# A step of the attention begins with half of its own weighing, and the last step but one is finished ahead of the last scores

## The chip, the cores and the metric

One core of a Trainium2 chip runs the whole program in one launch. The metric is the device time of that core in microseconds (us). Five engines work side by side and meet at semaphores: PE (TensorE, matrix products), DVE (VectorE), ACT (ScalarE), POOL (GpSimd) and SP (SyncE, which here only issues transfers).

## The reference

A network of two graph layers and two mixtures of experts over 6,250 nodes. The change lies in the first graph layer, an attention over 100,000 edges that are sorted by their target node:

```
a_src = jnp.sum(h * att_src, axis=-1)
a_dst = jnp.sum(h * att_dst, axis=-1)
e = jax.nn.leaky_relu(a_src[src] + a_dst[dst], NEG_SLOPE)
e_max = jax.ops.segment_max(e, dst, num_segments=N)
e_exp = jnp.exp(e - e_max[dst])
denom = jax.ops.segment_sum(e_exp, dst, num_segments=N)
alpha = e_exp / (denom[dst] + 1e-16)
msg = h[src] * alpha[:, :, None]
out = jax.ops.segment_sum(msg, dst, num_segments=N)
```

There are 8 heads of 32 numbers. The kernel sums the weighted rows and the weights together and divides at the end, and in place of the exact maximum it takes a running bound that it corrects by rescaling.

## The kernel before, in words

The edges are cut into 49 steps (`NS`, numbered 0 to 48) of 16 chunks of 128 edges. In `phase_attention` each engine has a program of its own, and the order in which its calls are written is the order in which the engine works; each engine is first in, first out.

- POOL gathers the source rows: 16 indirect transfers a step (L604, tile `room`, also called `msg`), into one of four slots. Slot k mod 4 may be filled again when PE has read step k-4 (`slot_read`).
- SP loads the target numbers of a step (`at_dst_row`, L828) when the scores of two steps before are done, and the rows of resets (L834) when `scan_edges` of two steps before is.
- DVE, for the step whose rows have landed: `scores` (L889, L892), `scan_chunks` (L898, L899: running maxima within chunks), `scan_step` (L905, L907) and `carry_over` (L916 to L922) across chunks, `scan_edges` (L927, L930), `shift_scores` (L937, L940) and `scale_less_one` (L944). The rows of the step before are meanwhile weighted in four quarters by `weigh` (L965), the output tile is rescaled (`rescale`, L974), and the sums are added to it (`add_first`, L948 and L951, once for each of the step's two halves p). `mark_t` (L866) and `take_spread` (L879) prepare steps further on.
- PE turns the scores (`turn_scores`, L1077), carries the ends of chunks (`cross_chunks`, L1081 to L1085; `carry_columns`, L1091), turns the maxima back (`turn_max`, L1097), spreads the scale (`spread_scale`, L1104), and multiplies the weighted rows (`first_half(k, s, p, half)`, L1109: 4 products, of which the trace shows two records each, so x8). Each waits for its quarter by `msg_done`. `spread_scores` (L1059) works three steps ahead.
- ACT computes the weights (`weights`, L1210, L1211), `take_carry` (L1202), and the 0/1 matrices for PE (L1181, L1189).

So body k runs the scores of step k+1 and the weighing of step k. Steps 0 to 43 are a hardware loop whose round holds four bodies; 44 to 48 are written out. `has(n, k)` says that step k+n exists: body 47 is the last that holds scores (those of step 48), and body 48 has only weighing, products and sums. Blocks that run only if a chunk group spans more than two node tiles (`further_windows`) stand behind each body; they wait for the sums added by `add_first`.

Of the kernel before, what the change touches and what calls it, by code (L numbers as in the profile page):

```python
# [62 lines left out]
NS = NCH // SC  # L63
# [44 lines left out]
def two_pairs(nc, eng, mem, body):  # L108

    at = slice(body, body + 2) if isinstance(body, int) else bass.ds(body, 2)  # L110
    _, words = nc.values_load_multi_w_load_instructions(mem.ranges[0:1, at], engines=[eng.engine])
    out = []
    for word in words:
        first = eng.snap((word & FIELD).with_bounds(min_val=0, max_val=NT - 1))
        count = eng.snap(((word >> COUNT_AT) & FIELD).with_bounds(min_val=1, max_val=NT))
        further = eng.snap(((word >> FURTHER_AT) & FURTHER_FIELD).with_bounds(min_val=0, max_val=NB * (NT - 1)))
        out.append((first, count, further))
    return out
# [618 lines left out]
def phase_attention(nc, mem, acc, msg, landed):  # L737
# [5 lines left out]
    LEAD = 3  # L743
    with ExitStack() as ctx:
# [68 lines left out]
        def has(n, k):  # L813
            return not isinstance(k, int) or k + n < NS

        def use_of(s, i):

            return 2 * i + s // 2 + 1
# [28 lines left out]
        def _(dve):  # L847
# [14 lines left out]
            def mark_t(k, p):  # L862
                dve.wait_ge(dst_in[p], 16 * k + 16)
                if not isinstance(k, int) or k > 0:
                    dve.wait_ge(first_spread, 2 * k + (p - 1))
                nc.vector.tensor_scalar(first_t[:, p, :], dst_row[:, p, :], col(mem.node_of, 2 * k + p), None,  # L866
                                        ALU.is_equal).then_inc(first_marked, 1)
# [86 lines left out]
            def add_first(k, p, pairs):  # L954
                dve.wait_ge(first_out, 2 * k + p + 2)
                dve.wait_ge(first_summed, 2 * k + p + 3)
                if p == 0:
                    dve.wait_ge(rescaled, k + 1)
                add_rows(p, k, p, pairs[0]).then_inc(first_out, 1)

            def weigh(k, s, quarter):
                dve.wait_ge(weight_out, k + 1)
                part = msg[:, s, quarter * HC:(quarter + 1) * HC, :].rearrange("p c (h w) -> p (c h) w", w=HW)
                of_part = weight_row[:, quarter * HC * HEADS:(quarter + 1) * HC * HEADS]
                nc.vector.tensor_tensor(part[:, :, 0:HD], part[:, :, 0:HD],  # L965
                                        of_part.unsqueeze(2).to_broadcast([P, HC * HEADS, HD]), ALU.mult).then_inc(msg_done, 1)

            def rescale(k, pairs):
                first, _, further = pairs
                dve.wait_ge(scale_spread, k + 1)  # L970
                dve.wait_ge(first_out, 2 * k + 2)
                dve.wait_ge(more_out, further + 1)
                of_tile = tile_at(acc, first).rearrange("p (h w) -> p h w", w=HW)
                nc.vector.scalar_tensor_tensor(of_tile, ps_r[:, 0:HEADS].unsqueeze(2).to_broadcast([P, HEADS, HW]), 1.0, of_tile,  # L974
                                               op0=ALU.add, op1=ALU.mult).then_inc(rescaled, 1)
# [33 lines left out]
            def body(k, s, i):  # L1009
                nxt = later(1, k, s, i)  # L1010
                pairs = two_pairs(nc, dve, mem, 2 * k)
                if has(1, k):
                    scores(*nxt)
                weigh(k, s, 0)
                if has(1, k):
                    scan_chunks(*nxt)
                if has(2, k):
                    take_spread(k + 2, (s + 2) % SLOTS)
                weigh(k, s, 1)
                if has(LEAD, k):  # L1020
                    ahead = two_pairs(nc, dve, mem, 2 * k + 2 * LEAD)
                    mark_t(k + LEAD, 0)
                if has(1, k):
                    scan_step(*nxt)
                    carry_over(*nxt)
                rescale(k, pairs[0])
                weigh(k, s, 2)
                if has(1, k):
                    scan_edges(*nxt)
                weigh(k, s, 3)  # L1030
                if has(LEAD, k):
                    mark_t(k + LEAD, 1)
                if has(1, k):
                    shift_scores(*nxt)
                    scale_less_one(k + 1)
                add_first(k, 0, pairs[0])
                add_first(k, 1, pairs[1])
                further_windows(k, 0, pairs[0])
                further_windows(k, 1, pairs[1])
                if has(LEAD, k):  # L1040
                    mark_more_t(k + LEAD, 0, ahead[0])
                    mark_more_t(k + LEAD, 1, ahead[1])
# [3 lines left out]
        def _(pe):  # L1046
# [52 lines left out]
            def spread_scale(k):  # L1099
                pe.wait_ge(scale_ready, k + 1)  # L1100
                pe.wait_ge(first_ready, 2 * k + 1)
                if not has(1, k):
                    pe.wait_ge(msg_done, 4 * k + 1)
                nc.tensor.matmul(ps_r[:, 0:HEADS], member[0][0:1, 0, :], scale_1[:, :], start=True, stop=True).then_inc(scale_spread, 1)  # L1104
# [7 lines left out]
            def first_half(k, s, p, half):  # L1112
                if half == 0:
                    pe.wait_ge(first_ready, 2 * k + p + 1)
                    pe.wait_ge(first_out, 2 * k + p + 1)
                    if p == 0:
                        pe.wait_ge(weighted, k + 1)
                pe.wait_ge(msg_done, 4 * k + 2 * p + half + 1)
                ins = products(p, k, s, p, half)
                if half == 1:  # L1120
                    ins.then_inc(first_summed, 1)
# [15 lines left out]
            turn_max(0)  # L1137

            def body(k, s, i):
                if has(1, k):  # L1140
                    turn_scores(k + 1)
                spread_scale(k)
                first_half(k, s, 0, 0)
                pairs = two_pairs(nc, pe, mem, 2 * k)
                if has(1, k):
                    cross_chunks(k + 1)
                first_half(k, s, 0, 1)
                if has(1, k):
                    carry_columns(k + 1)
                if has(LEAD, k):  # L1150
                    ahead = two_pairs(nc, pe, mem, 2 * k + 2 * LEAD)
                first_half(k, s, 1, 0)
                if has(1, k):
                    turn_max(k + 1)
                first_half(k, s, 1, 1)
                further_windows(k, s, 0, pairs[0])
                further_windows(k, s, 1, pairs[1])
                if has(LEAD, k):
                    spread_scores(k + LEAD, ahead, slot_read)
# [1420 lines left out]
```

## Time and profile before

| | |
|---|---|
| median of 3 runs | 3478.21 us (3478.12 to 3484.82) |
| time of the profiled execution | 3475.57 us |
| its span on the core | 3473.8 us |
| mean granted clock of TensorE | 0.864 |
| busy in the span | PE 72%, POOL 55%, DVE 46%, ACT 38% |

The span runs from the first to the last instruction that the profile shows. Shares of busy time are means over stages with different limits: the attention of the change fills about 130 to 1140 us of it, and what it is bound by is read from that stretch alone.

### The profile page before, as it was taken

The numbers are of one execution on the slowest core, as the hardware profiler recorded it, in microseconds if no ns is written. First come the engines' busy times: TensorE is split into PE (matmuls) and PEld (weight loads), VectorE is DVE, ScalarE is ACT, GpSimd is POOL, SyncE is SP. The second block draws the span as 40 slices with busy tenths as digits, with TensorE's granted clock in tenths as the row PEclk, the third lists the DMA queues.
The fourth block names the chain that finished last, engine by engine and source line by source line (L and its number), as shares of the span: only waits on it lengthen the run. The fifth ranks groups of instructions, "written<-read, shape, count | busy, mean of one in ns | idle before, by whom it ended". The sixth has DMA issues, their size and how long they took to land. (4 is left out here: it accounts for less than half of the span.)

```text
span 3473.8 us, 51187 instructions
## 1 busy us (share of the span) xinstructions
PE 2485.0 (72%) x12468; PEld 1984.6 (57%) x12469; DVE 1594.9 (46%) x3496; ACT 1320.6 (38%) x2875; POOL 1894.3 (55%) x2005
## 2 busy tenths in 40 slices
PE   5366666666666437999608888887888878649993
PEld 4244444444444336888507676776767744437772
DVE  5366666666666750111284444444444454621115
ACT  5444444444443324444343323233233224624441
POOL 0577777777775272222117777777777710553331
PEclk9687888887888558999859999999999989769996
DMA  5455555555453352222365555555555410432227
GB/s 154 132 141 146 139 140 146 139 141 145 139 140 93 110 209 88 84 78 83 121 192 160 159 152 159 153 158 158 152 159 158 145 31 2 145 128 86 88 85 252
DMA packets 319925, 459.47 MB, mean 132 GB/s; under 512 B 56729, under 2 KB 213962, under 8 KB 319498
## 3 DMA queue, kind: packets, MB, share of 16 engines
q0 software_dynamic: 94560, 261.75, 25.4%
q1 hardware_dynamic: 212888, 180.18, 17.5%
q10 hardware_dynamic: 12276, 15.62, 1.3%
q14 instruction: 167, 1.37, 0.1%
q8 instruction: 34, 0.56, 0.1%
HBM read 376.96 MB, written 80.39 MB: 132 GB/s over the span
## 5 line engine op out<-in xcount | busy, mean ns | idle before, releaser
L604 POOL DMA_INDIRECT room<-h_table,src_idx x784 | 747.6, 954 | 351.5 <-issue 238.6
L2182 POOL DMA_INDIRECT em_msg<-xn_table,src_idx x784 | 748.4, 955 | 337.7 <-issue 337.7
L1109 PE MATMUL at_ps<-room,at_member 128*128 128x264 f32 x1568 | 489.7, 466 | 70.3 <-DVE room L965 65.3
L2258 PE MATMUL em_pse<-em_We,em_attr_t 128*128 128x256 f32 x1552 | 397.5, 414 | 159.5 <-DVE em_msg L2206 159.5
L2206 DVE TENSOR_TENSOR em_msg<-em_pse,em_msg 128x1024 f32<-128x1024 f32 x196 | 230.8, 1219 | 550.9 <-DMA em_msg<-xn_table,src_idx 550.9
L2311 ACT ACTIVATE em_msg<-em_msg 128x1024 f32<-128x1024 f32 x196 | 207.2, 1057 | 684.5 <-DVE em_msg L2206 677.2
L2258 PEld LDWEIGHTS em_pse<-em_We,em_attr_t 128*128 128x128 f32 x1552 | 312.6, 206 | 228.5 <-DVE em_msg L2206 170.2
L1109 PEld LDWEIGHTS at_ps<-room,at_member 128*128 128x128 f32 x1568 | 337.7, 227 | 151.0 <-DVE room L965 83.8
L2265 PE MATMUL em_psa<-em_msg,em_member 128*128 128x256 f32 x1584 | 359.7, 380 | 3.3 <-DVE acc L2216 3.3
L2265 PEld LDWEIGHTS em_psa<-em_msg,em_member 128*128 128x128 f32 x1584 | 302.1, 191 | 45.1 <-DVE acc L2216 3.7
L1814 POOL DMA_INDIRECT y_table<-room,m0e_dest x104 | 99.7, 959 | 297.3 <-DVE room L1834 290.9
L965 DVE TENSOR_TENSOR room<-room,at_psw 128x1024 f32<-128x1024 f32 x196 | 236.4, 1207 | 0.5 <-issue 0.5
L1181 ACT ACTIVATE at_apart<-iota_row,key_e 128x128 bf16<-128x128 f32 x784 | 233.8, 386 | 0.4 <-issue 0.2
L1814 POOL DMA_INDIRECT y_table<-room,m1e_dest x102 | 97.8, 959 | 224.4 <-DVE room L1834 207.5
L1077 PE MATMUL at_pst<-ident,at_score 128*128 128x128 f32 x49 | 22.4, 458 | 255.1 <-DVE at_score L892 255.1
L1857 PE MATMUL m0e_psh<-room,acc 128*128 128x256 f32 x832 | 189.8, 381 | 3.9 <-issue 3.9
L1867 PE MATMUL m0e_psy<-m0e_w,acc 128*128 128x256 f32 x832 | 188.2, 379 | 0.0
L1893 ACT ACTIVATE acc<-m0e_psh,m_b 128x256 f32<-128x256 f32 x208 | 98.4, 473 | 218.8 <-PE m0e_psh L1857 218.8
L2247 PE MATMUL em_pst<-ident,em_attr 128*128 128x128 f32 x784 | 103.4, 276 | 105.7 <-DMA em_attr<-in_edge_attr_dram 105.7
L1857 PEld LDWEIGHTS m0e_psh<-room,acc 128*128 128x128 f32 x832 | 153.9, 191 | 31.5 <-issue 4.3
L1893 ACT ACTIVATE acc<-m1e_psh,m_b 128x256 f32<-128x256 f32 x204 | 96.6, 473 | 180.3 <-PE m1e_psh L1857 180.3
L1867 PEld LDWEIGHTS m0e_psy<-m0e_w,acc 128*128 128x128 f32 x832 | 154.0, 190 | 18.8
(403 smaller groups left out, 3820.8 us busy)
## 6 DMA issues: line engine op xcount, KB each, us to landing
em_attr<-in_edge_attr_dram SPq DMA_DIRECT2D x97, 512.0 KB, 4.2
room<-x_sorted SPq DMA_DIRECT2D x105, 258.0 KB, 2.7
at_dst_row<-dst_flat SPq DMA_DIRECT2D x98, 256.0 KB, 4.0
room<-h_table,src_idx POOLq DMA_INDIRECT x784
at_resets<-reset_flat SPq DMA_DIRECT2D x784, 8.0 KB
em_msg<-xn_table,src_idx POOLq DMA_INDIRECT x784, 2.8
room<-in_x_dram SPq DMA_DIRECT2D x12, 896.0 KB, 10.1
cn_rows<-y_table SPq DMA_DIRECT2D x5, 1792.0 KB, 10.2
```

Source lines behind the costliest of these rows:

```text
L604: pool.indirect_dma_start(msg[:, s, j, :], None, mem.h_table[:, :], bass.IndirectOffsetOnAxis(ap=mem.src_idx[:, c:c + 1].bitcast(u32), axi ...
L965: nc.vector.tensor_tensor(part[:, :, 0:HD], part[:, :, 0:HD], of_part.unsqueeze(2).to_broadcast([P, HC * HEADS, HD]), ALU.mult).then_inc(m ...
L1109: ins = nc.tensor.matmul(sums[which], member[which][:, j, :], msg[:, s, c, :], start=(j == 0), stop=(j == CB - 1))
L1181: ins = nc.scalar.activation(apart[p][:, j, :], mem.iota_row[:, :], ACT.Abs, bias=col(mem.key_e, b * CB + j), scale=-1.0)
L1814: pool.indirect_dma_start(mem.y_table[:, :], bass.IndirectOffsetOnAxis(ap=dest[:, j:j + 1].bitcast(u32), axis=0), y[:, j, :], None).then_i ...
L1857: ins = nc.tensor.matmul(ps_h[:, (l * HB + b) % 2, 0:EN], W[l][:, e, k, b * P:(b + 1) * P], src_t[:, k, :], start=(k == 0), stop=(k == kb ...
L1867: ins = nc.tensor.matmul(ps_y[:, j % 2, 0:D], hT[hiddens - 1][:, k, j * P:(j + 1) * P], W[hiddens][:, e, k, :], start=(k == 0), stop=(k == ...
L2182: pool.indirect_dma_start(msg[:, s, j, :], None, mem.xn_table[:, :], bass.IndirectOffsetOnAxis(ap=mem.src_idx[:, c:c + 1].bitcast(u32), ax ...
L2206: nc.vector.tensor_tensor(msg[:, s, half, :], ps_e[h][:, :, :], msg[:, s, half, :], ALU.add)\
L2258: ins = nc.tensor.matmul(ps_e[h][:, j, :], attr_t[:, s % 2, c * P:(c + 1) * P], We[:, :], start=True, stop=True)
L2265: ins = nc.tensor.matmul(ps_a[:, bank, 0:D], marks[:, j, :], msg[:, s, j, :], start=(j == 0), stop=(j == CB - 1))
L2311: nc.scalar.activation(msg[:, s, half, :], msg[:, s, half, :], ACT.Relu).then_inc(relu_done, 1)
```

## The change

In every body, DVE now weighs two quarters of step k ahead of the scores of step k+1, and PE multiplies them ahead of the turned scores. The other two quarters stand behind. For k = 47 (`last_but_one`) all four quarters, the rescaling and the first sum stand ahead of the scores, and on PE all 16 products of that step.

```diff
+        def last_but_one(k):
+            return isinstance(k, int) and k == NS - 2
 ...
             def body(k, s, i):                     # DVE
                 nxt = later(1, k, s, i)
                 pairs = two_pairs(nc, dve, mem, 2 * k)
+                weigh(k, s, 0)
+                weigh(k, s, 1)
+                if last_but_one(k):
+                    weigh(k, s, 2)
+                    weigh(k, s, 3)
+                    rescale(k, pairs[0])
+                    add_first(k, 0, pairs[0])
                 if has(1, k):
                     scores(*nxt)
-                weigh(k, s, 0)
+                if not last_but_one(k):
+                    weigh(k, s, 2)
                 if has(1, k):
                     scan_chunks(*nxt)
                 if has(2, k):
                     take_spread(k + 2, (s + 2) % SLOTS)
-                weigh(k, s, 1)
+                if not last_but_one(k):
+                    weigh(k, s, 3)
...
-                rescale(k, pairs[0])
-                weigh(k, s, 2)
+                if not last_but_one(k):
+                    rescale(k, pairs[0])
+                if has(LEAD, k):
+                    mark_t(k + LEAD, 1)
+                if last_but_one(k):
+                    add_first(k, 1, pairs[1])
                 if has(1, k):
                     scan_edges(*nxt)
-                weigh(k, s, 3)
-                if has(LEAD, k):
-                    mark_t(k + LEAD, 1)
+                if not last_but_one(k):
+                    add_first(k, 0, pairs[0])
                 if has(1, k):
                     shift_scores(*nxt)
                     scale_less_one(k + 1)
-                add_first(k, 0, pairs[0])
-                add_first(k, 1, pairs[1])
+                if not last_but_one(k):
+                    add_first(k, 1, pairs[1])
...
             def body(k, s, i):                     # PE
+                spread_scale(k)
+                first_half(k, s, 0, 0)
+                first_half(k, s, 0, 1)
+                pairs = two_pairs(nc, pe, mem, 2 * k)
+                if last_but_one(k):
+                    first_half(k, s, 1, 0)
+                    first_half(k, s, 1, 1)
                 if has(1, k):
                     turn_scores(k + 1)
-                spread_scale(k)
-                first_half(k, s, 0, 0)
-                pairs = two_pairs(nc, pe, mem, 2 * k)
+                if not last_but_one(k):
+                    first_half(k, s, 1, 0)
+                if has(LEAD, k):
+                    ahead = two_pairs(nc, pe, mem, 2 * k + 2 * LEAD)
                 if has(1, k):
                     cross_chunks(k + 1)
-                first_half(k, s, 0, 1)
+                if not last_but_one(k):
+                    first_half(k, s, 1, 1)
                 if has(1, k):
                     carry_columns(k + 1)
-                if has(LEAD, k):
-                    ahead = two_pairs(nc, pe, mem, 2 * k + 2 * LEAD)
-                first_half(k, s, 1, 0)
-                if has(1, k):
                     turn_max(k + 1)
-                first_half(k, s, 1, 1)
```

No instruction is added or taken away in the attention, and POOL's, SP's and ACT's programs stay as they are. New line numbers: from line 816 on 3 higher on DVE, 15 higher on PE.

The first place is the start of a body inside the loop, on DVE. `L889` is now `L892`, and `L965` (the weighing) is now `L968`. Before:

```order
L889 TENSOR_TENSOR at_score<-room,at_of_dst 128x128
L892 SCALAR_TENSOR_TENSOR at_score<-at_score 128x128
L965 TENSOR_TENSOR room<-room,at_psw 128x32x32
L898 SCALAR_TENSOR_TENSOR at_run_f<-at_resets,at_pst 128x128
L899 SCALAR_TENSOR_TENSOR at_run_b<-at_resets,at_pst 128x128
L879 TENSOR_REDUCE at_of_dst<-at_pss 128x128 x2
L965 TENSOR_TENSOR room<-room,at_psw 128x32x32
```

And now:

```order
L968 TENSOR_TENSOR room<-room,at_psw 128x32x32 x2
L892 TENSOR_TENSOR at_score<-room,at_of_dst 128x128
L895 SCALAR_TENSOR_TENSOR at_score<-at_score 128x128
L968 TENSOR_TENSOR room<-room,at_psw 128x32x32
L901 SCALAR_TENSOR_TENSOR at_run_f<-at_resets,at_pst 128x128
L902 SCALAR_TENSOR_TENSOR at_run_b<-at_resets,at_pst 128x128
L882 TENSOR_REDUCE at_of_dst<-at_pss 128x128 x2
L968 TENSOR_TENSOR room<-room,at_psw 128x32x32
```

Two quarters (x2) stand ahead of the scores, and between the scores and the rest of the body there are as many weighings as before in this piece; the two that followed further down are gone from there.

The second place is PE's body 47, the last but one. Before (`L1109` are products, `L1077` the turned scores of step 48):

```order
L1077 MATMUL at_pst<-ident,at_score 128x128
L1104 MATMUL at_psr<-at_scale,at_member 128x8
L1109 MATMUL at_ps<-room,at_member 128x264 x4
L111 TENSOR_LOAD ranges
L1081 MATMUL at_psc<-perm,at_run_f 1x136
L1082 MATMUL at_psc<-perm,at_run_b 1x136
L1085 MATMUL at_psc<-at_bound,ones 1x2x8
L1109 MATMUL at_ps<-room,at_member 128x264 x4
L1091 MATMUL at_pst<-ones,at_carry_row 128x1 x2
L1109 MATMUL at_ps<-room,at_member 128x264 x4
L1097 MATMUL at_pst<-ident,at_run_max 128x128
L1109 MATMUL at_ps<-room,at_member 128x264 x4
```

And now (`L1124` are the products, `L1092` the turned scores):

```order
L1119 MATMUL at_psr<-at_scale,at_member 128x8
L1124 MATMUL at_ps<-room,at_member 128x264 x8
L111 TENSOR_LOAD ranges
L1124 MATMUL at_ps<-room,at_member 128x264 x8
L1092 MATMUL at_pst<-ident,at_score 128x128
L1096 MATMUL at_psc<-perm,at_run_f 1x136
L1097 MATMUL at_psc<-perm,at_run_b 1x136
L1100 MATMUL at_psc<-at_bound,ones 1x2x8
L1106 MATMUL at_pst<-ones,at_carry_row 128x1 x2
L1112 MATMUL at_pst<-ident,at_run_max 128x128
```

All 16 products of step 47 stand ahead of the turned scores of step 48, and the chain from the scores to the maxima has none between its parts.

## Rows read from the trace of the kernel before

**Rows 1.** Groups of instructions, POOL, 100 to 1110 us

```profile
L604 POOL DMA_INDIRECT room<-h_table,src_idx x784 | 747.6, 954 | 351.5 <-issue 238.6 <-SPq L612 112.9
```

**Rows 2.** Groups of instructions on DVE, 200 to 1100 us

```profile
L965 DVE TENSOR_TENSOR room<-room,at_psw 128x1024 f32<-128x1024 f32 x180 | 217.2, 1207 | 0.0
L889 DVE TENSOR_TENSOR at_score<-room,at_of_dst 128x128 f32<-128x128 f32 x45 | 17.6, 390 | 192.9 <-DMA room<-h_table,src_idx 178.5 <-issue 14.4
```

**Rows 3.** Timeline of body 27: start, duration, engine, ..., [idle before]

```profile
701.96 0.39 DVE L889 TENSOR_TENSOR at_score<-room,at_of_dst 128x128 f32<-128x128 f32 x1 [4.79 <-DMA room<-h_table,src_idx]
703.86 3.89 PE L1109 MATMUL at_ps<-room,at_member 128*128 128x264 f32 x8
714.34 2.05 PE L1109 MATMUL at_ps<-room,at_member 128*128 128x264 f32 x8
717.05 0.48 DVE L951 SCALAR_TENSOR_TENSOR acc<-at_ps,in_next,acc 128x264 f32 x1
722.09 0.39 DVE L889 TENSOR_TENSOR at_score<-room,at_of_dst 128x128 f32<-128x128 f32 x1 [4.56 <-DMA room<-h_table,src_idx]
```

**Rows 4.** Timeline, scores that found their rows landed (bodies 1 and 8)

```profile
182.90 0.39 DVE L889 TENSOR_TENSOR at_score<-room,at_of_dst 128x128 f32<-128x128 f32 x1 [1.85 <-issue]
321.75 0.39 DVE L889 TENSOR_TENSOR at_score<-room,at_of_dst 128x128 f32<-128x128 f32 x1 [4.82 <-issue]
```

**Rows 5.** Timeline, two gathers under DVE instructions, and groups of POOL, 717 to 722 us

```profile
1068.41 0.48 DVE L866 TENSOR_SCALAR at_first_t<-at_dst_row,node_of 128x1024 bf16<-128x1024 int16 x1
1068.51 1.20 POOL L604 DMA_INDIRECT room<-h_table,src_idx  x1 [0.30 <-issue]
...
1089.11 1.21 DVE L965 TENSOR_TENSOR room<-room,at_psw 128x1024 f32<-128x1024 f32 x1
1090.12 0.94 POOL L604 DMA_INDIRECT room<-h_table,src_idx  x1 [0.30 <-issue]
...
L604 POOL DMA_INDIRECT room<-h_table,src_idx x5 | 4.7, 944 | 1.5 <-issue 1.5
```

**Rows 6.** Timeline, body 46: its scores of step 47, its last sum

```profile
1085.79 0.39 DVE L889 TENSOR_TENSOR at_score<-room,at_of_dst 128x128 f32<-128x128 f32 x1 [5.60 <-DMA room<-h_table,src_idx]
1100.91 0.48 DVE L951 SCALAR_TENSOR_TENSOR acc<-at_ps,in_next,acc 128x264 f32 x1
```

**Rows 7.** Timeline, bodies 47 and 48 and the next phase

```profile
1105.57 0.39 DVE L889 TENSOR_TENSOR at_score<-room,at_of_dst 128x128 f32<-128x128 f32 x1 [4.18 <-DMA room<-h_table,src_idx]
1106.34 0.47 PE L1077 MATMUL at_pst<-ident,at_score 128*128 128x128 f32 x1 [6.14 <-DVE at_score L892]
1107.66 0.39 DVE L899 TENSOR_TENSOR_SCAN at_run_b<-at_resets,at_pst 128x128 f32<-128x128 f32 x1
1110.96 0.39 PE L1081 MATMUL at_psc<-perm,at_run_f 128*1 128x136 f32 x2
1112.08 0.38 DVE L907 TENSOR_TENSOR_SCAN at_carry_row<-at_chain_reset,at_psc 1x128 f32<-1x128 f32 x1
1113.61 0.52 PEld L1091 LDWEIGHTS at_pst<-ones,at_carry_row 1*128 1x128 f32 x4 [0.34 <-DVE at_bound L922]
1115.44 0.48 DVE L930 TENSOR_TENSOR_SCAN at_run_max<-at_resets,at_carry_col,at_run_to 128x128 f32<-128x128 f32 x1
1116.80 0.14 PEld L1097 LDWEIGHTS at_pst<-ident,at_run_max 128*128 128x128 f32 x1
1117.94 0.15 DVE L944 TENSOR_SCALAR at_scale<-at_scale 1x8 f32<-1x8 f32 x1
1119.85 0.48 DVE L951 SCALAR_TENSOR_TENSOR acc<-at_ps,in_next,acc 128x264 f32 x1
1120.86 2.35 DVE L965 TENSOR_TENSOR room<-room,at_psw 128x1024 f32<-128x1024 f32 x2 [0.53 <-issue]
1122.51 7.39 PE L1109 MATMUL at_ps<-room,at_member 128*128 128x264 f32 x32
1130.60 0.48 DVE L951 SCALAR_TENSOR_TENSOR acc<-at_ps,in_next,acc 128x264 f32 x1
1144.64 0.35 SPq L1330 DMA_DIRECT2D m0r_bias<-in_L_gnn_bias_dram  x1
```

**Rows 8.** Busy time by stretch: PE, PEld, DVE, ACT, POOL, PEclk, DMA share, GB/s

```profile
1104.00:1105.00 1.00, 0.00 (x0) 0.00 (x0) 0.00 (x0) 1.00 (x5) 0.00 (x0) 0.50 0.44 55
1111.00:1112.00 1.00, 1.00 (x9) 0.62 (x9) 0.25 (x1) 0.00 (x0) 0.00 (x0) 1.00 0.00 0
```

## The prediction

> **What bounds the kernel now.** I first read the groups of POOL over the attention. All 784 gathers stand in one group: 954 ns each, and between two of them 0.30 us of issue (238.6 us over 783 gaps); no other wait but the one ahead of the first [rows 1]. So POOL issues without a pause: 16 x (0.954 + 0.305) = 20.1 us a step, for 49 steps, and it never waits for a slot. The second view is the groups of DVE. The weighings are never waited for in their place (idle 0.0), while the scores wait 192.9 us in 45 steps, 178.5 of it for gathered rows: 4.3 us a step [rows 2]. The third is the timeline of one step: scores at 701.96, last sum over at 717.53, next scores at 722.09, which are 20.1 us after the first ones; DVE is idle for 4.56 us ahead of them, until rows land [rows 3]. So in the loop the engines follow POOL, and work that moves from behind the scores to ahead of them moves into that idle time. Only behind the last gather is compute alone on the path: the scores of step 48 begin at 1105.57, the first weighing of step 48 at 1120.86, its last sum ends at 1131.08, and the next phase issues its first transfer at 1144.64 [rows 7].
>
> **The loop, bodies 0 to 45.** Each has the same instructions as before. DVE needs 15.6 us from scores to the last sum [rows 3]; with two weighings ahead (2.35 us the pair, [rows 7]) that is 13.2 us. PE's first product behind the scores now runs soon after other products, so I expect 2.05 us for it in place of 3.89 [rows 3], and 13.2 becomes 11.4. Then come the gap between bodies, 1.85 us where nothing is waited for, and 4.82 us where the loop goes back (every fourth body) [rows 4]; then the first weighing, 1.2 us, and two products of 2.05 us, which PE must finish ahead of the turned scores. From one turning to the next, with 0.8 us from scores to turning, that makes 11.4 - 0.8 + 1.85 + 1.2 + 4.1 = 17.8 us, and 20.8 in the fourth body: 74.2 us for four. With one product of each step at the slow 3.89 (+1.84) it is 81.6, of which a part is hidden by what DVE does meanwhile. Four steps of POOL take 80.2. I take the loop as covered and cost it at 0, but the cover is thin: see the rivals. SP's loads start after scores and `scan_edges` as before, the second a little earlier, and are wanted three steps ahead; nothing there.
>
> **The gathers.** Their own length is the term that all of the phase hangs on. With DVE idle (717 to 722 us) a gather takes 944 ns, on the mean 954: 10 ns x 784 = 7.8 us in all are lost to something. One instance shows it: `mark_t` (L866) begins at 1068.41, a gather at 1068.51 lasts 1.20 in place of 0.95 [rows 1, 5]. A weighing (L965) that lay over the start of a gather at 1090.12 left it at 0.94 [rows 5]. A body now has its second `mark_t` ahead of `scan_edges`, and which instructions meet the start of a gather is drawn anew. Bounds: none meets, -7.8 us; one more meets in every step at that instance's price, 49 x 0.25 = +12 us. I take 0, as the number of such instructions is unchanged.
>
> The Trainium skill (SBUF — State Buffer, Who interferes with whom) states that VectorE in a two-port mode, which `tensor_scalar` can enter, locks GpSimd out of a shared port until it ends, and that an instruction with at most one SBUF input outside these modes does not; the weighing reads SBUF once and PSUM once. Taken at its worst, every one of the 98 `mark_t` (0.48 us) would hold a gather up for its length, 47 us by that page; the row of all gathers has room for 7.8 us, so the sum goes by the row.
>
> **The end, body by body.** Body 46 began its scores at 1085.79 and ended at 1101.39 [rows 6]. Now it ends between 1101.39 - 2.35 - 1.84 = 1097.2 and 1099.0 (if the first product stays slow). Body 47 then weighs all four quarters: 0.53 us of issue, and 1.2 us for the first. PE starts its four groups of products at about 1098.9 and needs 4 x 2.05 = 8.2 us: 1107.1; with one slow group 1109.0; with the later start as well 1110.8. I take 1109.0, because PE is nearly idle ahead of them, as it is ahead of the 3.89 of rows 3. All this stands ahead of the turned scores of step 48, which before came at 1106.34 [rows 7]. So **the turning is 2.7 us later** (0.8 to 4.5). That is the price of the change; the rows landed at 1105.57, and the scores themselves may begin up to 1 us late, which is hidden behind it.
>
> From turning to the first weighing of step 48 it took 1120.86 - 1106.34 = 14.5 us. What falls out of that, from [rows 7]: the wait of `cross_chunks` for products, 1108.05 to 1110.96, 2.8 us after an engine hop; that of `carry_columns`, 1112.46 to 1113.61, 1.1; that of `turn_max`, 1115.92 to 1116.80, 0.8; and the two sums behind `scale_less_one`, 1118.09 to 1120.33, 2.2. Ahead of `scan_edges` a sum of 0.9 us takes the place of a weighing of 1.2: 0.3. Together 7.2, so 7.3 us remain. PE does next to nothing in them, and an idle PE falls to half its clock: it stood idle for 6.14 us up to 1106.34 [rows 7], and the granted clock at 1104 is 0.50 (the level of 1.2 GHz), against 1.00 at 1111, behind four busy microseconds [rows 8]. `cross_chunks` and `turn_max` then take some 0.5 us more each: 8.3 at most. I take 7.9: the first weighing of step 48 begins at 1109.0 + 7.9 = 1116.9, **4.0 us sooner** than 1120.86.
>
> From there the end is bound by PE's 16 products, 7.39 us at full clock, and 10.2 us pass until the last sum [rows 7]. Now they begin after an almost idle stretch, as in the middle of the loop, so one group of four takes 3.89 for 2.05: +1.8 us (two groups: +3.7). **Sum: -4.0 + 1.8 = -2.2 us.** Best case 1107.1 + 7.3 and fast products: -6.5. Worst: 1110.8 + 8.3 and two slow groups: +1.9. Behind the last sum (1131.08 to 1144.64 and on) nothing is changed.
>
> The sum is made against the profiled execution, 3475.57 us around a span of 3473.8; the median is 3478.21, 2.6 us more. The difference is carried over: 3478.2 - 2.2 = **3476.0 us**.
>
> **The rivals.** Two tenths of a per cent, 7.0 us, are about what a measurement of this kernel can tell from no change; the bounds are 3471.3 and 3485.2.
> - *The last step's scores wait too long* (0.07). If all four groups of step 47 run slow (4 x 3.89 = 15.6 us from 1098.9), turning comes at 1114.5, the first weighing at 1122.8, 1.9 us later than before, and with +1.8 behind it the time is 3481.9. For it: PE is idle ahead. Against: in rows 3 the fourth group runs at 2.05, so the clock comes back within the step.
> - *The gathers get longer* (0.06). The moved `mark_t` meets the start of a gather in every step, +12 us: 3476.0 + 12 = 3488, slower. It decides from 9.2 us on, that is 49 times 0.19. For it: the phase between POOL and DVE repeats with each step, since both follow the landing. Against: over 45 steps the scores' wait is not constant, so the phase drifts [rows 3].
> - *They get shorter* (0.06): up to -7.8, 3468.2, faster.
> - *Compute becomes the bound of the loop* (0.05), slower. With two slow groups in each step four steps take 74.2 + 8 x 1.84 = 88.9 us or, if half of what is added is hidden, 81.6; against POOL's 80.2 that is 1.4 to 8.7 us a round, times 11 rounds, 15 to 96 us: 3491 and up. It decides where four steps pass 80.2. Against: PE's idle stretches get shorter, not longer. For it: the body where the loop goes back starts 3 us late [rows 4].
> - The forecast (0.76): from -6.5 to +1.9, 3471.7 to 3480.1.
>
> **How the numbers follow.** The time is the forecast's, 3476.0. The range takes in the forecast and the first rival: 3471 to 3482; it leaves out the other three, 0.17 in all. Faster by over 0.2%: 0.06 of the shorter gathers, 0.03 of the forecast's best end. Slower: 0.05 of the longer ones, 0.05 of the compute-bound loop.
>
> **What the profile after would show.** POOL's 784 gathers still with nothing but issue between them, and a mean of 950 to 958 ns (else the gathers' rivals). Scores still waiting for rows in nearly every step, but only 1 to 3 us (if they wait for issue, the loop is bound by compute). The last gather landing near 1105.6; turned scores of step 48 at about 1109, not 1106.3; 7 to 8 us from there to the first weighing; the 16 products taking 9 us, not 7.4; the next phase's first transfer near 1142.4. Wrong would be any of: turned scores behind 1112, a wait of POOL for `slot_read`, a gather's mean above 966 ns.

## The result, and the profile after

| | before | after |
|---|---|---|
| median of 17 runs, measured together | 3484.82 us (3478.12 to 3490.32) | 3474.66 us (3468.05 to 3478.53) |
| profiled execution, its span | 3475.57, 3473.8 us | 3473.11, 3471.4 us |
| mean granted clock of TensorE | 0.864 | 0.847 |

The ratio is 0.9975, with a 95% interval of 0.9968 to 0.9981: 8.7 us less, faster by slightly over 0.2%, an outcome that had been given a chance of 0.09. (The two medians themselves lie 10.2 us apart; differences below go by the ratios, except where medians are named.) The time itself came where it was forecast (3476.0, range 3471 to 3482). The step did not: -2.2 us was forecast, and the spans of the two profiled executions differ by 2.4, but the runs differ by 8.7. The median of three that the prediction started from, 3478.21, was low: with 17 runs it is 3484.82. So the time is right by luck: a start that was 6.6 us too low and a step that was 6.5 us too small cancel. The rest of this document is about the 6 us between.

First the loop of the changed kernel. The groups of POOL (100 to 1110 us) and of DVE (200 to 1100 us), which answer to [rows 1, 2], columns as there:

```profile
L604 POOL DMA_INDIRECT room<-h_table,src_idx x784 | 747.4, 953 | 352.8 <-issue 238.3 <-SPq L612 114.2 <-POOLq L612 0.3
...
L968 DVE TENSOR_TENSOR room<-room,at_psw 128x1024 f32<-128x1024 f32 x181 | 216.1, 1215 | 104.4 <-issue 104.4
L892 DVE TENSOR_TENSOR at_score<-room,at_of_dst 128x128 f32<-128x128 f32 x45 | 17.5, 390 | 165.3 <-DMA room<-h_table,src_idx 165.3
```

POOL still issues without a pause. The scores wait for rows and for nothing else, 3.7 us a step, although two weighings now stand ahead of them. The idle time that opens a body (104.4 us at L968, the gap between bodies) is shown apart now; both together are 6.0 us a step, where [rows 2] had 4.3. So the rest of a step, in which DVE works or waits for its partners inside the body, became 1.7 us shorter, and POOL sets the pace as before.

The timeline of bodies 46 to 48 of the changed kernel, which answers to [rows 6, 7]:

```profile
1095.56 0.48 DVE L954 SCALAR_TENSOR_TENSOR acc<-at_ps,in_next,acc 128x264 f32 x1
...
1098.28 9.06 PE L1124 MATMUL at_ps<-room,at_member 128*128 128x264 f32 x32 [2.40 <-DVE room L968]
...
1106.65 0.39 DVE L892 TENSOR_TENSOR at_score<-room,at_of_dst 128x128 f32<-128x128 f32 x1 [1.89 <-DMA room<-h_table,src_idx]
1107.42 0.33 PE L1092 MATMUL at_pst<-ident,at_score 128*128 128x128 f32 x1
...
1108.57 0.39 PE L1096 MATMUL at_psc<-perm,at_run_f 128*1 128x136 f32 x2 [0.82 <-DVE at_run_b L902]
...
1112.68 0.48 PE L1112 MATMUL at_pst<-ident,at_run_max 128*128 128x128 f32 x1 [1.94 <-DVE at_run_max L933]
...
1114.88 4.62 DVE L968 TENSOR_TENSOR room<-room,at_psw 128x1024 f32<-128x1024 f32 x4 [0.93 <-ACT at_psw L1229]
1116.74 10.07 PE L1124 MATMUL at_ps<-room,at_member 128*128 128x264 f32 x32
...
1127.51 0.48 DVE L954 SCALAR_TENSOR_TENSOR acc<-at_ps,in_next,acc 128x264 f32 x1
1129.58 5.22 PE L1124 MATMUL at_psr<-room,at_member 128*128 128x264 f32 x16 [2.77 <-DVE at_member L860]
...
1142.71 0.35 SPq L1349 DMA_DIRECT2D m0r_bias<-in_L_gnn_bias_dram  x1
1142.76 0.26 DVE L1437 TENSOR_SCALAR m0r_psrh<-acc 128x56 f32<-128x56 f32 x1 [6.89 <-PEq L87]
```

All 16 products of step 47 are over at 1107.34, 0.7 us behind the landing of the last rows and just ahead of the turned scores. Each part of the chain waits for its partner alone, and PE does next to nothing between 1108 and 1116.7. The products of step 48 then take 10.07 us. The busy time by 1-us stretch shows why (columns as in [rows 8]):

```profile
1113.00:1114.00 1.00, 0.16 (x1) 0.00 (x0) 0.72 (x3) 0.08 (x1) 0.00 (x0) 0.50 0.00 0
...
1119.00:1120.00 1.00, 1.00 (x4) 0.70 (x3) 0.83 (x2) 0.00 (x0) 0.00 (x0) 0.50 0.00 0
1122.00:1123.00 1.00, 1.00 (x5) 0.80 (x5) 0.00 (x0) 0.00 (x0) 0.00 (x0) 0.90 0.00 0
```

The clock is at 0.50 (1.2 GHz) when they begin and comes back in the microsecond of 1122.

### The profile page after: what moved, and what is told of

It reads as the page before. It is cut to its first block and busy times, and to the rows that moved or that the text cites. A ratio compares the mean times of both kernels' runs of the same rounds, so it can differ in the third digit from the quotient of the medians.

```text
span 3471.4 us, 51220 instructions
## 1 busy us (share of the span) xinstructions
PE 2525.0 (73%) x12468; PEld 2030.8 (59%) x12469; DVE 1592.2 (46%) x3496; ACT 1308.5 (38%) x2875; POOL 1892.8 (55%) x2005
## 5 line engine op out<-in xcount | busy, mean ns | idle before, releaser
L1124 PE MATMUL at_ps<-room,at_member 128*128 128x264 f32 x1568 | 494.6, 478 | 141.1 <-DVE room L968 141.0
L1124 PEld LDWEIGHTS at_ps<-room,at_member 128*128 128x128 f32 x1568 | 362.7, 240 | 233.3 <-DVE room L968 146.3
L968 DVE TENSOR_TENSOR room<-room,at_psw 128x1024 f32<-128x1024 f32 x196 | 233.7, 1215 | 109.2 <-issue 107.7
L1221 ACT ACTIVATE at_carry_col<-at_pst 128x2 f32<-128x2 f32 x49 | 8.4, 172 | 436.4 <-PE at_pst L1106 436.4
## 6 DMA issues: line engine op xcount, KB each, us to landing
cn_rows<-y_table SPq DMA_DIRECT2D x5, 1792.0 KB, 10.2
```

The lines of the kernel that those rows point to most:

```text
L1124: ins = nc.tensor.matmul(sums[which], member[which][:, j, :], msg[:, s, c, :], start=(j == 0), stop=(j == CB - 1))
```

## The experiments

Twelve kernels were run, four at a time on one chip. Every trace is cut at the same four places for the table: start of the first gather; end of the last (the last rows land some 3 us after it); first DVE instruction of the next phase; end of the span. All in us.

| trace | first gather | gathers, first to last | last gather to next phase | next phase to end | span | products of step 48, further windows |
|---|---|---|---|---|---|---|
| before | 116.2 | 986.2 | 42.3 | 2329.1 | 3473.8 | 7.39, 3.83 |
| b_again | 117.4 | 985.4 | 48.6 | 2334.0 | 3485.4 | 10.00, 6.88 |
| b_third | 116.3 | 987.8 | 48.7 | 2334.1 | 3486.9 | 10.03, 6.89 |
| after | 117.5 | 986.0 | 39.3 | 2328.6 | 3471.4 | 10.07, 5.22 |
| a_again | 120.7 | 984.5 | 37.0 | 2328.8 | 3470.9 | 8.95, 3.83 |
| a_third | 120.5 | 985.7 | 39.5 | 2329.1 | 3474.8 | 10.14, 5.26 |
| a_fourth | 115.9 | 986.1 | 39.2 | 2328.8 | 3470.1 | 10.05, 5.21 |
| loop_only | 117.4 | 984.4 | 43.0 | 2329.6 | 3474.4 | 9.86, 3.83 |
| tail_only | 120.6 | 984.9 | 44.4 | 2329.2 | 3479.1 | 9.22, 3.83 |
| before_busy | 117.4 | 987.4 | 44.9 | 2328.6 | 3478.3 | 8.87, 3.83 |
| before_long | 120.5 | 987.8 | 43.1 | 2329.9 | 3481.3 | 7.39, 3.83 |
| before_f32 | 120.9 | 986.9 | 43.4 | 2330.4 | 3481.6 | 7.39, 3.83 |
| after_busy | 115.8 | 984.9 | 36.8 | 2329.4 | 3466.8 | 8.90, 3.83 |
| after_f32 | 119.4 | 985.4 | 36.5 | 2330.4 | 3471.7 | 7.39, 3.83 |

The first column lies ahead of the change and moves by 5 us between executions of one kernel: that alone makes a single pair of profiles worth little for a change of this size. In the pair of `before` and `after` the first gather came 1.3 us later, the gathers took 0.2 less, the end 3.0 less and the rest of the program 0.5 less: that this adds up to the -2.4 that had been forecast so nearly is in part chance.

### b_again: the kernel before, word for word

> The kernel before, word for word, for a second profiled execution: the first one (3475.57 us) was shorter than each of the 17 timed runs (3478.12 to 3490.32). Theory G (in most runs of the old order the stream of gathers is longer than in that trace): last gather issued behind 1105 us, POOL's mean gather above 957 ns, span about 3482 us. Theory L (the scores of the last steps find their rows later): stream as before, but the time from last gather to last sum above 30 us. Theory N (only noise of the other phases): attention as before within 2 us, the difference elsewhere.

3482.34 us (3477.72 to 3487.90), ratio 0.9999 (0.999 to 1.0008). Its trace is 11.6 us longer than the first one. The timeline of its bodies 47 and 48, two of its 1-us stretches, and two of the kernel before's first trace, at the same places of the chain:

```profile
1105.96 0.39 DVE L889 TENSOR_TENSOR at_score<-room,at_of_dst 128x128 f32<-128x128 f32 x1 [5.08 <-DMA room<-h_table,src_idx]
...
1123.51 10.00 PE L1109 MATMUL at_ps<-room,at_member 128*128 128x264 f32 x32
...
1136.29 6.88 PE L1109 MATMUL at_psr<-room,at_member 128*128 128x264 f32 x16 [2.77 <-DVE at_member L857]
...
1151.36 0.26 DVE L1418 TENSOR_SCALAR m0r_psrh<-acc 128x56 f32<-128x56 f32 x1 [7.13 <-PEq L87]
```

```profile
1122.00:1123.00 1.00, 0.00 (x0) 0.01 (x1) 1.00 (x2) 0.00 (x0) 0.00 (x0) 0.50 0.00 0
1124.00:1125.00 1.00, 1.00 (x4) 0.69 (x4) 0.94 (x3) 0.00 (x0) 0.00 (x0) 0.50 0.00 0
```

```profile
1121.00:1122.00 1.00, 0.00 (x0) 0.00 (x0) 1.00 (x2) 0.00 (x0) 0.00 (x0) 1.00 0.00 0
1122.00:1123.00 1.00, 0.77 (x4) 0.75 (x5) 1.00 (x2) 0.00 (x0) 0.00 (x0) 1.00 0.00 0
```

The last rows land within 0.4 us of where they did in [rows 7]. What differs is behind them. In both traces PE stands idle for some 3 us ahead of the products of step 48; in the first the granted clock stayed at 1.00 and they took 7.39 us, here it is 0.50 at 1122 and they take 10.00. The same happens ahead of the further windows: 6.88 for 3.83. That is 5.7 of the 6.3 us between the two ends (45.4 against 39.1 from landing to next phase). So the trace that the prediction read was one in which the clock held at both places. None of the three theories came as written: the last gather was issued at 1101.8 us and the mean is 952 ns (against G), the last sum came 28.7 us behind the landing, not over 30 (L came nearest), and from the first gather to the next phase it took 5.5 us longer, not within 2 (against N).

### a_again: the changed kernel, word for word

> The changed kernel, word for word, for a second trace and a time beside the parts: 8.7 us below before (ratio 0.9975). All theories: last gather issued near 1103 us, 21 us from the last rows to the last sum.

3473.42 us (3470.69 to 3478.49), ratio 0.9976 (0.9965 to 0.9986). Its end is like the first one's: 33.8 us from the landing of the last rows to the next phase, 36.1 in the first trace. The gain is real: 8.4 us by the ratio, 10.1 by the medians.

### loop_only: the new order in all bodies, but not the special case of body 47

```diff
         def last_but_one(k):
-            return isinstance(k, int) and k == NS - 2
+            return False
```

> Two quarters ahead of the scores in every body, body 47 like the others. Theory G: 4 to 6 us below before, as the stream of gathers gets shorter or steadier. Theory of the end alone: behind the last rows two weighings and a product group fewer, 2 us below before.

3479.57 us (3474.80 to 3483.55), ratio 0.9990 (0.9981 to 0.9999): 3.5 us less, between the 4 to 6 of the one theory and the 2 of the other, so it decides for neither.

### tail_only: bodies 0 to 46 as before, body 47 as in the changed kernel

```diff
+            def body_before(k, s, i):
...
+            def body(k, s, i):
+                (body_new if last_but_one(k) else body_before)(k, s, i)
```

`body_before` holds the old order, `body_new` that of the changed kernel; DVE and PE have a pair each.

> Only body 47 as in the new order, bodies 0 to 46 as before. If the gain is the end alone (landing of the last rows to last sum 25.5 us before, 21.3 after): 4 us below before, ratio 0.9988. Theory G: that and nothing more, so some 4 to 5 us are missing against the full change. Since body 46 here ends later, products of step 47 may push the turned scores back by 2 us: then 2 us below.

3480.87 us (3478.63 to 3486.37), ratio 0.9993 (0.9984 to 1.0002), which by itself can't be told from no change. The timeline of its bodies 47 and 48:

```profile
1106.42 10.41 PE L1160 MATMUL at_ps<-room,at_member 128*128 128x264 f32 x32 [3.12 <-DVE room L968]
...
1114.19 0.38 DVE L892 TENSOR_TENSOR at_score<-room,at_of_dst 128x128 f32<-128x128 f32 x1
1116.67 0.27 PE L1128 MATMUL at_pst<-ident,at_score 128*128 128x128 f32 x1
...
1125.92 9.22 PE L1160 MATMUL at_ps<-room,at_member 128*128 128x264 f32 x32
```

Body 46 in the old order ends too late: step 47's products start at 1106.42, not 1098.28, and the scores of step 48 don't wait for rows but for the sum ahead of them. The turned scores came 11.2 us behind the last gather's end, in the first trace of the kernel before 3.9: pushed back by 7, not by the 2 of the expectation. The loop's order alone brings 3.5 us by its ratio, the new body 47 alone 2.4, both together 8.4 on the same chip (a_again). Each of these numbers has an interval of some 3 us to either side, so the times alone don't show that the halves need each other. The timelines do: the early end of body 46, which only the loop's new order gives, is what body 47's order lives on. In the changed kernel step 47's products start 5.2 us ahead of the last gather's end, here 0.9 us behind it.

### before_busy, before_long, before_f32: the old order, but PE is kept at work

```diff
+            def keep_busy(n):
+                pe.wait_ge(taken, NS)
+                for _ in range(n):
+                    nc.tensor.matmul(ps_s[:, 0, 0:P], zeros[:, :], zeros[:, :], start=True, stop=True, skip_group_check=True)
...
                 if has(1, k):
                     turn_max(k + 1)
                 first_half(k, s, 1, 1)
+                if isinstance(k, int) and k >= NS - 2:
+                    keep_busy(20)
```

The bank, that of `spread_scores`, has been read for the last time by then (`taken`). before_long has 40 of these, before_f32 has 10 products of f32 `iota_row` in their place (the trace shows two records of each).

> Theory C (the clock of TensorE in the old order's end): in the profiles of the kernel before, the products of step 48 took 7.39 us in one execution and 10.00 in another, and the products of the further windows 3.83 and 6.88, each behind a stretch of some 3 us in which PE stood idle. Here PE is given 20 small products of zeros, in a bank that nothing reads any more, behind the last product group of bodies 47 and 48, so that it does not stand idle there. Expected: products of step 48 at 7.4 to 7.8 us, further windows at 3.8, the next phase's first DVE instruction 39 to 40 us behind the landing of the last rows, and a time 3 to 7 us below the kernel before's (3476.5 to 3480.5 beside 3483.5). Rival (the clock is not what parts the executions, or the gain sits in the rest of the program): the same time as the kernel before within 2 us, whatever the products take here. A cost of the fillers themselves (real products queued behind them) would show as a turn of 1 to 3 us slower and the products of step 48 beginning later than 1123.5.

> The kernel before with 40 small products of bf16 zeros (2.6 us by the 1.28 us that 20 took) behind the last product group of bodies 47 and 48, in place of 20. With 20 the granted clock still fell to 0.50 at 1125.2, ahead of the products of step 48, which took 8.87 us (between 7.39 and 10.0), and the further windows took 3.83 each time; the time was 3480.07 beside 3483.23. Theory: the stretch without work is now under 1 us, the clock stays at 1.00, products of step 48 7.4 to 7.6 us, and the time is 1 to 1.5 us below that of 20: 3478 to 3479.5 beside 3483. Rival (products of zeros do not keep the clock up, whatever their number): the clock falls all the same, products of step 48 9 to 10 us.

> The kernel before with 10 products of 128x128 f32 with non-zero contents (some 0.21 us each) at the same two places. If PE's being in use is what keeps the clock, this reads as the 40 products of zeros do: products of step 48 7.4 to 7.6 us, further windows 3.8, time 3478 to 3479.5 beside 3483. If only products of this kind do, the clock falls with the zeros and not here.

| | median (range), 11 runs each | ratio |
|---|---|---|
| before_busy | 3480.07 (3475.13 to 3482.76) | 0.9989 (0.9980 to 0.9998) |
| before_long | 3482.02 (3478.46 to 3483.55) | 0.9993 (0.9984 to 1.0002) |
| before_f32 | 3480.26 (3477.82 to 3483.33) | 0.9994 (0.9985 to 1.0003) |

The timeline of PE in before_long:

```profile
1125.66 2.40 PE L1126 MATMUL at_pss<-at_zeros 128*128 128x128 bf16 x40
1128.91 0.35 PE L1104 MATMUL at_psr<-at_scale,at_member 1*128 1x8 f32 x2 [0.85 <-DVE room L965]
1129.20 7.39 PE L1109 MATMUL at_ps<-room,at_member 128*128 128x264 f32 x32
1136.42 2.40 PE L1126 MATMUL at_pss<-at_zeros 128*128 128x128 bf16 x40
1139.36 3.83 PE L1109 MATMUL at_psr<-room,at_member 128*128 128x264 f32 x16 [0.54 <-DVE at_member L857]
```

In before_busy, with an idle time of 1.97 us left behind the 20, the clock still fell once, before the products of step 48 (1-us stretches):

```profile
1124.00:1125.00 1.00, 0.00 (x0) 0.00 (x0) 0.76 (x1) 0.00 (x0) 0.00 (x0) 1.00 0.00 0
1125.00:1126.00 1.00, 0.39 (x2) 0.42 (x2) 1.00 (x2) 0.00 (x0) 0.00 (x0) 0.83 0.00 0
1126.00:1127.00 1.00, 1.00 (x3) 0.86 (x4) 0.99 (x3) 0.00 (x0) 0.00 (x0) 0.50 0.00 0
```

The products took 8.87 us there, and 7.39 with 40 fillers, or with 10 non-zero ones of the same total length: products of zeros keep the clock as well. So work of no use, added to the idle stretches of the old order, gave it nearly the end of its luckiest trace (43.1 and 43.4 us from the last gather, against 42.3, 48.6 and 48.7). That is one trace of each kernel, and the first trace of the kernel before shows that the clock can hold without fillers too; the times have to bear it out. The ratios give 3.8, 2.4 and 2.1 us less (in before_long 1.6 by the medians), and the intervals of the last two reach no change. The time of before_busy lies within what was expected (its products do not: 7.4 to 7.8); those of before_long and before_f32 fell short of it (3478 to 3479.5). But the 22 runs of these two together lie 3.3 us below the 31 of the kernel before on the same chip, mean against mean, with a 95% interval of 2.0 to 4.6. It is seen best in the long executions: of the 33 runs of the three kernels none is above 3484 us, of the hundred or so of the kernel before four in ten are. This fits a loss that some executions have and others not.

### b_third and a_third: third traces

> The kernel before, word for word, for a third trace. Theory C: the spread between its executions lies in the clock behind PE's idle stretches, so the products of step 48 take either 7.4 or about 10 us and the further windows either 3.8 or about 6.9, and the way from the landing of the last rows to the next phase is 39 us plus what of this is slow. Rival: all four numbers as in the first trace.

> The changed kernel, word for word, for a third trace. Expected: from the landing of the last rows to the next phase's first DVE instruction 33.5 to 36.5 us, of it the products of step 48 at 9 to 10 us and the further windows 3.8 to 5.2. Rival (the first two traces were lucky ones, as one of before's was): 38 us or more here.

3488.64 and 3476.51 us, one run each. b_third repeats b_again to 0.1 us in the end and in what follows it, as theory C has it, and a_third repeats the first trace of the changed kernel (36.2 us from the landing of the last rows to the next phase, within the 33.5 to 36.5 expected).

### after_busy and after_f32: fillers between the parts of the new chain

```diff
                     carry_columns(k + 1)
+                    if last_but_one(k):
+                        keep_busy(12)
                     turn_max(k + 1)
+                if last_but_one(k):
+                    keep_busy(20)
```

Also 4 each behind `turn_scores` and `cross_chunks`, and 20 in body 48; in after_f32 1, 1, 3, 10 and 10 of the f32 kind.

> The changed kernel with small products of zeros on PE between the parts of step 48's chain in body 47 (4, 4, 12 and 20 of them) and 20 in body 48 ahead of the further windows. In the changed kernel's two profiles the products of step 48 took 10.07 and 8.95 us and the further windows 5.22 and 3.83. Theory C: products of step 48 at 7.4 to 7.8, further windows 3.8, so 1.3 to 4 us of span less than the changed kernel: 3469.5 to 3472 beside its 3473.5 to 3474.7. Rival (what PE does in its idle stretches does not matter): the same as the changed kernel within 1 us. If the fillers stand in the way of the chain's small products, the first weighing of step 48 comes later than 8 us behind the turned scores, and the gain is that much smaller.

> The changed kernel with non-zero f32 products between the parts of step 48's chain (1, 1, 3 and 10) and 10 in body 48 ahead of the further windows. With products of zeros there the clock still fell at 1110.6 and the products of step 48 took 8.90 us. If non-zero ones keep the clock: products of step 48 7.4 to 7.6 us and further windows 3.8, so 1.5 to 2.5 us below the changed kernel on the same chip. Rival: 9 to 10 us for the products, the same time as the changed kernel within 1 us.

after_busy 3472.09 us (3468.51 to 3475.40), ratio 0.9972 (0.9960 to 0.9984); after_f32 3474.55 (3467.66 to 3475.71), ratio 0.9973 (0.9963 to 0.9983). The timeline of PE in after_f32:

```profile
1115.14 3.93 PE L1141 MATMUL at_pss<-iota_row 128*128 128x128 f32 x20
1119.00 0.44 PE L1119 MATMUL at_psr<-at_scale,at_member 1*128 1x8 f32 x2
1119.36 7.39 PE L1124 MATMUL at_ps<-room,at_member 128*128 128x264 f32 x32
1126.59 2.39 PE L1141 MATMUL at_pss<-iota_row 128*128 128x128 f32 x20
1129.53 3.83 PE L1124 MATMUL at_psr<-room,at_member 128*128 128x264 f32 x16 [0.55 <-DVE at_member L860]
```

In after_busy's trace the products of step 48 took 8.90 us, not the 7.4 to 7.8 expected: with the fillers of zeros between the parts the clock fell all the same. In after_f32 the clock fell in the stretch of 1115, the first group of fillers took 3.93 us in place of the 2.39 of the second, and had given the clock back by the time the real products came: 7.39 us for them, and 36.5 us from the last gather to the next phase, against 37.0 to 39.5. In the time this cannot be seen: the ratio is that of the changed kernel (a_fourth, below) within its interval. Neither kernel is shown to beat it.

### a_fourth: the changed kernel beside them

> The changed kernel, word for word, beside the others on the same chip: 3472.5 to 3475.5, ratio to the kernel before 0.997 to 0.998; from the landing of the last rows to the next phase's first DVE instruction 33.5 to 36.5 us, and 2328.5 to 2329.5 us from there to the end of the span, as in its three traces so far. Rival (the five us more that two of three traces of the kernel before show behind the attention are drawn in any kernel alike): 2334 here.

3473.93 us (3470.89 to 3477.08), ratio 0.9974 (0.9965 to 0.9983); 36.1 us from the landing of the last rows to the next phase, and 2328.8 us behind it, so the five us more of b_again and b_third are not drawn here. The changed kernel has been measured three times now: 0.9975, 0.9976, 0.9974.

## Why the prediction was right in the time and too small in the step

**The bound, and the loop at 0: right.** POOL's gathers have only issue between them, and the scores wait for rows in 46 of 49 steps, never for issue (it was 4 steps before). The wait is 3.7 us on the mean, not 1 to 3: the body became shorter than I had worked out. (Four steps of POOL are 4 x 20.14 = 80.6 us by [rows 1], not 80.2; that adds 0.4 us a round to the cover.) The rival of a compute-bound loop is refuted, by that and by loop_only, which is not slower. The clock was no help, as I had thought it would be, when PE's idle stretches got shorter: over the loop it fell. Busy time from 110 to 1100 us, after:

```profile
110.00:1100.00 990.00, 657.43 (x3810) 490.04 (x3811) 621.36 (x1377) 429.74 (x1275) 744.54 (x781) 0.76 0.51 141
```

and of the kernel before, from its first trace:

```profile
110.00:1100.00 990.00, 629.42 (x3804) 455.81 (x3804) 619.39 (x1369) 437.06 (x1262) 745.73 (x782) 0.81 0.51 140
```

PE works longer at a lower clock, and it costs nothing, because PE is not what the loop waits for. The clock matters only where compute is alone on the path.

**The gathers at 0: a small gain.** The mean is 953 ns (951 to 953 in the four traces of the changed kernel), and from first to last gather the seven traces with the new loop need 985.3 us on the mean, the seven with the old one 986.6: -1.4 us, with ranges that overlap (984.4 to 986.1, 984.9 to 987.8; three of the fourteen traces are of kernels with fillers in the old order and two in the new one). Neither rival came. Of the `mark_t` that the price rested on, 35 lay over the start of a gather in the changed kernel and 45 before, and the gathers under them were longer by 3.8 and 3.0 us in all: far from the 47 us of the worst case, and not what parts the two kernels.

**The end, for the changed kernel: right, by errors that cancel.** Body 46 ended at 1096.04 (forecast 1097.2 to 1099.0), step 47's products took 9.06 us, the turned scores came at 1107.42 (1109.0; in the other traces 1109.51, 1110.22 and 1105.97), and 7.5 us passed to the first weighing (7.9). The products took 10.07 us (9.2; 8.95 to 10.14 in the others), and the further windows, which I had left as they were, 5.22 in place of 3.83. The next phase's first transfer came at 1142.71, forecast 1142.4, but the last gather had ended 1.1 us later than in the first trace, at 1103.5. From there on the end was 3.0 us shorter than in the first trace, and 2.2 had been forecast.

**The end, for the kernel before: this step failed.** The sum's starting point takes 7.39 us for its products, 3.83 for its further windows and 39.1 us from landing to next phase from one trace, as if they were the kernel's. The runs showed 10.00 and 6.88 in the two other traces, and 7.39 and 3.83 again in the two in which fillers left PE under 1 us without work there. I had written of the changed order that an idle PE falls to half its clock, and charged it 1.8 us for it; the old order has two idle stretches as well, some 3 us ahead of the products and 2.8 ahead of the further windows, and I took it that the clock holds there because it had held once. The mechanism was right; the old end was 5.7 us too short against two of its three traces, since what the new order was compared with was a best case. The step of -2.2 us is a difference to that best case, and not to the kernel's median. That the profiled execution was shorter than all three runs was in front of me, and I carried the 2.6 us over as a constant, when it was a sign that this execution was no typical one. It is the shortest of all executions of the kernel before, of which there are now some hundred.

The Trainium skill (TensorE: Matmul & The Clock Gate, Part 1: The HAM clock gate) says that a hardware block sets this clock by how busy PE has been, and that this gate has two levels and none between. The 1-us stretches agree: 0.50 or 1.00, with values between only where it changes.

**The account of the 8.7 us.** At a clock that holds, the old end takes 42.3 to 43.4 us from the last gather (first trace, before_long, before_f32), the new one 38.7 on the mean of its four traces: -4.2. The clock lost in the old end is worth 2.1 to 3.8 by the ratios of the kernels with fillers, on the mean -2.8. The gathers: -1.4. Together -8.4. The first is an argument from traces of a few executions each; the second is measured, to some 1.3 us either way and with whatever else the fillers moved; the third is at the edge of the scatter. So the account is consistent with the 8.7 us and is not shown term by term.

**What stays open.** Behind the attention, where no instruction was changed, b_again and b_third need 4 to 5 us more than every other trace (2334.0 and 2334.1 against 2328.6 to 2330.4). Against the first trace alone, the larger part seems to lie in the second router. A stretch of 20 us, equally far from the start of the next phase, in the first trace of the kernel before, in b_again, and in a_again:

```profile
2979.69:2999.69 20.00, 12.66 (x58) 8.41 (x59) 12.53 (x56) 14.58 (x23) 9.77 (x11) 0.76 0.19 67
```

```profile
2986.36:3006.36 20.00, 16.95 (x59) 12.30 (x57) 8.43 (x36) 12.56 (x21) 9.08 (x10) 0.50 0.19 67
```

```profile
2977.11:2997.11 20.00, 16.39 (x57) 11.73 (x56) 9.01 (x35) 12.33 (x20) 8.83 (x10) 0.59 0.17 60
```

As many products take 16.95 us at 0.50 as take 12.66 at 0.76. It is the same kind of loss, in another place. But it does not tell b_again and b_third from the rest: a_again shows nearly the same. The 10 us there, from the first trace's DVE instruction 1835 us behind the start of the next phase to the one at 1845, are 3.2 to 3.3 us longer in ten of the fourteen traces, three of the changed kernel among them; only `before`, after, tail_only and after_busy are without it. What parts b_again and b_third from those eight others is spread over the stages ahead of it, and no single place was found. Whether the kernel before draws it more often than the changed one, and whether the length of the attention has a part in it, was not tried. If it does, the account above has a fourth term, and the fillers' gain holds some of it.

## What to carry to other kernels

Ahead of a sum against one profile, ask of each term whether it would be the same in the next execution: the price of products behind a short idle stretch of PE was 7.39 us in one execution and 10.00 in the next, and a profile shows only the one that was drawn. Where the profiled execution is shorter than every timed run, take a second trace before the difference is carried over as a constant. An order that pulls a chain's parts together pays where compute is alone on the path, behind the last transfer, and its two halves can need each other: here the early end of one body is what the next one's order lives on.

## What the runs showed of the hardware

- Behind idle stretches of PE of the same 3 us the granted clock fell in some executions and held in others: 16 products took 7.39, 10.00 and 10.03 us in the kernel before and 8.95 to 10.14 in the changed one, the 8 of the further windows 3.83, 5.2 or 6.9. Behind an idle time of 1.97 us, with fillers ahead of it, it fell in the one trace taken; behind idle times of 0.85 and 0.54 it held in the two traces taken.
- Small bf16 products of zeros held the clock as well as f32 products of non-zero numbers of the same total length (before_long and before_f32, 7.39 us each, one trace each).
- Between executions of one program the first gather began anywhere from 115.9 to 120.7 us (the changed kernel), and the time scattered over 15 us (the kernel before).
